# Loads and statistics of the third channel group, and the 11x11 taps, moved to earlier jobs

## The diff under test

- The 11x11 taps are laid out, summed and split during job 0 (before: jobs 1 to 3), and the buffers of the second layer's matrices are cleared during job 0 (before: 1). The taps are stored to HBM at job 1 (before: 4), and the first two second-layer matrices are loaded at job 2 (before: 5 and 6).
- Halves 4 and 5 of x are loaded at jobs 2 and 3 (before: 7 and 9). The third group's first normalisation is at job 8 (before: 12), so its channels are measured at jobs 4, 4, 5, 5, 6, 7 (before: 8, 8, 9, 10, 11, 11). One channel of the fourth group is measured at job 18 (before: 16).
- ScalarE gathers, and VectorE takes the moments of, a first-layer normalisation later within the job.
- At jobs 37 to 39 GpSimd clears the two late matrix buffers one before and one after other work, ScalarE copies the middle of job 39 later, and VectorE takes the moments after the output.
- For the first two jobs VectorE makes the low part of x before the differences.

```diff
--- before.py
+++ after.py
@@ -192,7 +192,7 @@
 
 
 
-NORM1_AT = {g: AT[(FIRST, g, 0)] - AHEAD - (1 if g == 1 else 2) for g in range(1, GROUPS)}
+NORM1_AT = {g: AT[(FIRST, g, 0)] - AHEAD - {1: 1, 2: 6, 3: 2}[g] for g in range(1, GROUPS)}
 NORM2_AT = {g: AT[(FIRST, g, CG - 1)] + (1 if g == 0 else 2) for g in range(GROUPS)}
 NORM_AT = {**{(FIRST, g): n for g, n in NORM1_AT.items()}, **{(SECOND, g): n for g, n in NORM2_AT.items()}}
 NORMS = [(FIRST, 0)] + sorted(NORM_AT, key=lambda x: NORM_AT[x])
@@ -203,7 +203,7 @@
 
 SPREAD = NORMS[1:]
 
-MEASURED_AHEAD = {1: (2, 2, 2, 1, 1, 1), 2: (4, 4, 3, 2, 1, 1), 3: (10, 8, 6, 4, 2, 1)}
+MEASURED_AHEAD = {1: (2, 2, 2, 1, 1, 1), 2: (4, 4, 3, 3, 2, 1), 3: (10, 6, 6, 4, 2, 1)}
 MEASURED_AT = {}
 for g, n in NORM1_AT.items():
     for c in range(CG):
@@ -213,7 +213,7 @@
 STORED_AT = {}
 for h in range(2, X_HALVES):
     STORED_AT.setdefault(AT[(SECOND, h // 2, CH * (h % 2) + CH - 1)] + 2, []).append(h)
-LOADED_AT = {1: [2], 2: [3], 7: [4], 9: [5]}
+LOADED_AT = {1: [2], 2: [3, 4], 3: [5]}
 LAST = GROUPS - 1
 assert X_RING == 2 * LAST
 CHANNEL_STORED_AT = {AT[(SECOND, 0, c)] + 2: c for c in range(CG)}
@@ -628,22 +628,20 @@
                                 load_second(sp, N_EARLY + b, BAND_ORDER)
                     elif next_in_block(k) is not None:
                         load_second(sp, next_in_block(k), BAND_ORDER)
-                if n == 4:
+                if n == 1:
+                    sp.wait_ge(padded1_stored, 16 * 9)
+                for h in LOADED_AT.get(n, []):
+                    if h == X_RING - 2:
+                        sp.wait_ge(padded2_stored, 16 * 2)
+                        sp.wait_ge(toep2_zeroed, 1)
+                        for k in range(T_RING):
+                            load_second(sp, k, BAND_ORDER)
+                    load_x(h)
+                if n == 1:
                     sp.wait_ge(w2_lo_ready, 2)
                     for e, size in enumerate((f2.plane, size2)):
                         sp.dma_start(padded2[:, e * f2.plane:e * f2.plane + size], padded2_tile[QUARTER * e:QUARTER * e + C, 0:size]
                                      ).then_inc(padded2_stored, 16)
-                if n == 5:
-                    sp.wait_ge(padded2_stored, 16 * 2)
-                    sp.wait_ge(toep2_zeroed, 1)
-
-                    load_second(sp, 0, BAND_ORDER)
-                if n == 6:
-                    load_second(sp, 1, BAND_ORDER)
-                if n == 1:
-                    sp.wait_ge(padded1_stored, 16 * 9)
-                for h in LOADED_AT.get(n, []):
-                    load_x(h)
                 if n in CHANNEL_LOADED_AT:
                     c = CHANNEL_LOADED_AT[n]
                     h, at = 2 * LAST + c // CH, c % CH
@@ -742,18 +740,21 @@
                                         ).then_inc(residual_added, 1)
 
             for n in range(len(JOBS)):
+                def clear(b):
+                    pool.wait_ge(conv_done, FIRST_JOBS[-2] + 1)
+                    nc.gpsimd.memset(toep1[:, 0, b * f2.block:(b + 1) * f2.block].bitcast(F32), 0.0).then_inc(idle_cleared, 1)
+
+                if n == LAST_FIRST:
+                    clear(0)
                 for k in transposed_during(n):
                     differences(k)
-                if n == LAST_FIRST:
-
-                    pool.wait_ge(conv_done, FIRST_JOBS[-2] + 1)
-                    for b in range(LATE_BLOCKS):
-                        nc.gpsimd.memset(toep1[:, 0, b * f2.block:(b + 1) * f2.block].bitcast(F32), 0.0).then_inc(idle_cleared, 1)
+                if n == 0:
+                    nc.gpsimd.memset(toep2[:].bitcast(F32), 0.0).then_inc(toep2_zeroed, 1)
+                    pool.wait_ge(toep2_zeroed, 1)
                 if not adds_on_vector(n):
                     add_residual(n)
-                if n == 1:
-                    nc.gpsimd.memset(toep2[:].bitcast(F32), 0.0).then_inc(toep2_zeroed, 1)
-                    pool.wait_ge(toep2_zeroed, 1)
+                if n == LAST_FIRST:
+                    clear(1)
 
         @block.scalar
         def _(act):
@@ -941,15 +942,18 @@
 
             for n in range(len(JOBS)):
                 spread = NORMS_AT[n]
-                if not copied_ahead(n):
+                if not copied_ahead(n) and n != LAST_FIRST + 2:
                     copy_middle(n)
                 if n + AHEAD in JUST_NORMED:
                     normalise(n + AHEAD)
                 for x in spread:
-                    if x[0] == FIRST:
+                    if x[0] == FIRST and waits_for_own(n):
                         gather(*x)
                 if n + AHEAD + 1 not in JUST_NORMED:
                     normalise(n + AHEAD + 1)
+                if n == 0:
+                    lay_taps2()
+                    high_taps2()
                 if copied_ahead(n + 1):
                     copy_middle(n + 1)
                 if waits_for_own(n):
@@ -964,8 +968,12 @@
                 else:
                     high_inner(n + AHEAD)
                     for x in spread:
+                        if x[0] == FIRST:
+                            gather(*x)
                         deviation(*x)
                     high_outer(n + AHEAD)
+                    if n == LAST_FIRST + 1:
+                        copy_middle(n + 1)
                     if n > 0 and is_first(n - 1):
                         statistics2(n - 1)
                 for x in spread:
@@ -973,10 +981,6 @@
                 for x in NORMS_AT.get(n + 1, []):
                     if x[0] == SECOND and x[1] > 0:
                         gather(*x)
-                if n == 1:
-                    lay_taps2()
-                if n == 2:
-                    high_taps2()
 
         @block.vector
         def _(dve):
@@ -1180,8 +1184,8 @@
             normalisation(FIRST, 0)
             for n in range(AHEAD):
                 transpose_in(n)
+                low_inner(n)
                 differences(n)
-                low_inner(n)
                 low_outer(n)
 
             for n in range(len(JOBS)):
@@ -1198,8 +1202,11 @@
                         statistics1(g, c)
 
                 spread = NORMS_AT[n]
+                after_sums = [x for x in spread if is_nested(n) and x == (SECOND, 0)]
+                after_low = [x for x in spread if is_nested(n) and x[0] == FIRST]
+                after_out = [x for x in spread if n > LAST_FIRST]
                 for x in spread:
-                    if x != (SECOND, 0):
+                    if x not in after_sums + after_low + after_out:
                         moments(*x)
 
                 def inverses():
@@ -1211,9 +1218,8 @@
                     inverses()
                     low_outer(ahead)
 
-                if n == 2:
+                if n == 0:
                     sum_taps2()
-                if n == 3:
                     low_taps2()
                 if copied_ahead(n):
                     outputs(n)
@@ -1229,13 +1235,19 @@
                     measure()
                 elif is_nested(n):
                     combine(n)
-                    if (SECOND, 0) in spread:
-                        moments(SECOND, 0)
+                    for x in after_sums:
+                        moments(*x)
+                    assert not after_low or holder < n
                     if left and holder < n:
                         low_inner(ahead)
-                        inverses()
+                        for x in after_low:
+                            moments(*x)
+                        if not after_low:
+                            inverses()
                         if n + 3 in transposed_during(n):
                             transpose_in(n + 3)
+                        if after_low:
+                            inverses()
                     outputs(n)
                     transpose_out(n)
                     if left and holder < n:
@@ -1246,6 +1258,8 @@
                 elif n > LAST_FIRST:
                     outputs(n)
                     transpose_out(n)
+                    for x in after_out:
+                        moments(*x)
                     if left:
                         low_inner(ahead)
                         inverses()
```

## The program it belongs to

```python
def reference(x, w1, bias, coord, radius, weights):          # x: (32, 192, 56, 56), float32
    k2 = kernels_11x11(coord, radius, weights)               # 4 points give each channel's 11x11 taps
    x = x + depthwise_conv(group_norm(x), w1, pad=15) + bias # 31x31 taps, one filter a channel
    x = x + depthwise_conv(group_norm(x), k2, pad=5)         # 11x11 taps
    return x

def group_norm(v, G=32, eps=1e-05):                          # 6 channels a group, over channels and pixels
    m, s = mean(v), var(v)
    return (v - m) / sqrt(s + eps)
```

## Baseline

| | |
|---|---|
| time, median of 3 runs | 488.44 us (485.87 to 489.99) |
| the profiled execution's own time | 485.85 us |
| its span, slowest core | 484.2 us (cores: 481.4 to 484.2) |
| PE busy | 424.1 us, 88% |
| DVE busy | 402.9 us, 83% |
| POOL busy | 311.9 us, 64% |
| ACT busy | 282.1 us, 58% |
| HBM read, written | 73.34 MB, 12.40 MB |
| chain that ended last | PE 35%, SyncE's queue 16%, DVE 15%, issue 14%, ACT 7%, POOL 7%, DMA 5% |

### Profiler output for the unedited kernel

How to read it: one execution, slowest core, us unless ns; L and a number is a source line. 1 busy time by engine, 2 the same in 40 slices (tenths; PEclk the granted TensorE clock), 3 DMA queues, 4 the chain that set the end, 5 groups by cost and what they waited for, 6 DMA issues and landing times.

```text
span 484.2 us, 9355 instructions; the slowest of 8 cores (481.4 to 484.2 us)
## 1 busy us (share of the span) xinstructions
PE 424.1 (88%) x3096; PEld 402.7 (83%) x3096; DVE 402.9 (83%) x451; ACT 282.1 (58%) x498; POOL 311.9 (64%) x199
## 2 busy tenths in 40 slices
PE   0079999988988996999999997999999998878984
PEld 0069999988987996999899996999999998766773
DVE  5774479786769968999999998999999957869996
ACT  6351545768566555747765568486666453785530
POOL 9675384577567736688779776778777753813330
PEclk9999999999899998899999999899999998989998
DMA  7696969999999998999999999999979920361522
GB/s 189 153 205 157 240 182 173 206 201 204 192 222 185 214 207 198 225 188 217 217 207 222 192 218 183 189 254 188 181 138 245 193 48 3 69 198 31 173 117 114
DMA packets 124932, 86.36 MB, mean 178 GB/s; under 512 B 68452, under 2 KB 120804, under 8 KB 123732
## 3 DMA queue, kind: packets, MB, share of 16 engines
q1 hardware_dynamic: 124456, 85.74, 84.3%
q10 hardware_dynamic: 428, 0.02, 0.1%
HBM read 73.34 MB, written 12.40 MB: 177 GB/s over the span
## 4 chain that ended last, share of the span: by engine, by line
PE 35%; SPq 16%; DVE 15%; issue 14%; ACT 7%; POOL 7%; DMA 5%; DVEq 0%; ACTq 0%; POOLq 0%
PE acc L1298 35%; SPq L556 15%; DMA raw<-x 5%; DVE xt L1074 3%; DVE acc L1104 3%; POOL xt L731 2%; DVE raw L1125 2%; DVE x_lo L1084 1%; DVE yt L1115 1%; POOL xt L724 1%; DVE x_lo L1089 1%; ACT images L772 1%; POOL xt L728 1%; DVE part L1062 1%; POOL raw L741 1%
## 5 line engine op out<-in xcount | busy, mean ns | idle before, releaser
L1298 PE MATMUL acc<-x_hi,toep 128*112 128x224 f32 (+3 forms) x2064 | 413.5, 299 | 53.4 <-DVE x_lo L1084 40.4
L1298 PEld LDWEIGHTS acc<-x_hi,toep 128*112 128x112 f32 x2064 | 327.8, 186 | 70.0 <-issue 60.8
L1298 PE MATMUL acc<-x_lo,toep 128*112 128x224 f32 (+4 forms) x1032 | 309.2, 300 | 0.0
L1298 PEld LDWEIGHTS acc<-x_lo,toep 128*112 128x112 f32 x1032 | 192.4, 186 | 4.4
L798 ACT ACTIVATE x_hi<-xt 128x960 fp32r<-128x960 f32 (+1 forms) x48 | 57.7, 1203 | 71.4 <-POOL xt L729 59.3
L731 POOL TENSOR_TENSOR xt<-xt 128x960 f32<-128x960 f32 x24 | 54.4, 2266 | 59.8 <-DVE xt L1074 57.9
L724 POOL TENSOR_TENSOR xt<-xt 128x960 f32<-128x960 f32 x20 | 45.3, 2264 | 66.6 <-DVE xt L1074 66.6
L741 POOL TENSOR_TENSOR raw<-yt,raw 128x896 f32<-128x896 f32 x24 | 73.9, 3078 | 22.1 <-DVE yt L1115 21.6
L1089 DVE TENSOR_TENSOR x_lo<-xt,x_hi 128x960 fp32r<-128x960 f32 (+1 forms) x48 | 78.8, 1642 | 11.0 <-ACT x_hi L798 11.0
L772 ACT ACTIVATE images<-raw,norm 128x896 f32<-128x896 f32 x48 | 55.4, 1154 | 38.6 <-DVE xt L1074 36.4
L1104 DVE TENSOR_TENSOR acc<-acc,yt 128x896 f32<-128x896 f32 x48 | 51.8, 1079 | 19.3 <-PE acc L1298 17.6
(11 more groups left out here) (86 smaller groups left out, 198.8 us busy)
## 6 DMA issues: line engine op xcount, KB each, us to landing
toep<-padded SPq DMA_DIRECT2D x20, 460.0 KB
toep<-padded SPq DMA_DIRECT2D x24, 368.0 KB
toep<-padded SPq DMA_DIRECT2D x20, 390.0 KB
toep<-padded SPq DMA_DIRECT2D x24, 312.0 KB
out<-raw SPq DMA_DIRECT2D x5, 1344.0 KB, 6.1
toep<-padded SPq DMA_DIRECT2D x20, 310.0 KB
toep<-padded SPq DMA_DIRECT2D x24, 248.0 KB
toep<-padded SPq DMA_DIRECT2D x48, 117.0 KB
```

Source lines behind the costliest of these rows:

```text
L1298: last = nc.tensor.matmul(dst, matrix(n, w, part), src[:, cols].rearrange("p (j b) -> p j b", b=B), start=(m == matrices[0][0] and part == ...
```

## Expected

The prediction took DMA transfers to bound the kernel up to 200 us. Gains of 11.7 us less 6 us of new waiting gave near 6 us gained, so 482.5 us, range 475 to 489 us.

## On the chip

New time over old: 1.0066, so slower.

The changed kernel takes 491.01 us (median of 17 runs, 489.1 to 493.98) against 487.6 us for the kernel before beside it. The ratio is 1.0066, with a 95% interval of 1.0045 to 1.0087, so it is slower by 0.66%, about 3.2 us. A ratio here goes by the executions within 1.5% of their kernel's shortest, with both halves of the chip alike, and where that leaves out many of a kernel's executions the text gives the median of all beside it. In the profiled execution (491.21 us) the slowest core's span is 489.4 us against 484.2. The mean over the eight cores is 485.9 us against 482.8, both worked out from the cores' spans.

The account below looks back on a forecast made before the run.

Parts of the forecast that it names:

- The late half 5 of x costs TensorE time from 150 to 200 us: From 150 to 200 us: loading half 5 early removes 5.81 us of idle time and 3.5 us of slow clock.
- The sum: Whole kernel: 11.7 us won less 6 us of new waiting, near 6 us gained.
- The 1.84 us of idle time at 108 us are won as well: From 108 to 120 us, with DMA engines full: TensorE's 1.84 us of idle time goes.
- Only 3.7 us of transfer time are empty from 60 to 72 us: From 60 to 72 us: DMA share is 0.69, so 3.7 us of transfer time are free for the moved loads.
- TensorE waits 5 to 7 us at jobs 4 and 5: At jobs 4 and 5: their matrices are delayed, and TensorE waits 5 to 7 us that it didn't wait before.
- The clock at jobs 4 and 5: At jobs 4 and 5: the forecast gain counted no clock loss; only the rival had the clock falling, without a size.
- The rival: Jobs 4 and 5: matrices queue behind 13.4 us of x, TensorE waits 14 us, clock falls, 492 us; no chance given.
- the 1% that had 0.33: Whole kernel: a time within 1% of the kernel before, given a chance of 0.33.
- After 200 us nothing changes, and half a microsecond comes from the lead-in and the order at jobs 37 to 39: After 200 us: no change expected; low part first in the lead-in and order at jobs 37 to 39: about 0.5 us won.

## Review

### Why the prediction was wrong

The main cause of the slower time: too many bytes are put in front of the matrices that TensorE multiplies by. A job is the convolution of one channel by one layer, and its matrices, like x, come by one DMA queue. Halves 4 and 5 of x (2.75 MB, the third group of channels) and the first two second-layer matrices (0.75 MB) are loaded ahead of the first-layer matrices of jobs 4 and 5, where the DMA engines have little room: in the kernel before their busy share is 0.69 from 60 to 72 us and 1.02 or more from there to 120 us. Those matrices land later, and TensorE waits for them: 12.1 us at the starts of jobs 4 and 5 on the slowest core, where it waited for nothing before. Taking either load out makes the kernel faster again. With the loads, the measuring and the normalisation of the third group put back, job 5 started on TensorE at 93.0 us instead of 105.5, and the kernel took 487.84 us in the median of ten executions, 0.999 of the kernel before beside it (0.989 by the four shortest), instead of 1.007. With the two second-layer matrices alone put back, and both halves of x still early, it took 486.77 us, 0.9945 of the kernel before. So neither load alone makes the kernel slower than before; both together do.

- *The late half 5 of x costs TensorE time from 150 to 200 us.* Right in kind. In jobs 13 and 14 the changed kernel wins back 7 us. It keeps them with the third group measured and normalised as late as before (job 15 at 212.0 us against 211.5), so the load's arrival is the cause. The sum had 5.81 us of idle time and 3.5 us of slow clock for this stretch. Of the 5.81 us only 3.91 were the gap behind half 5; the other 1.9 were a wait for matrices. The clock did rise from 0.93 to 1.00, but the idle time only fell to 5.09 us: new waits came in, 3.5 us for the low part of x and 1.3 us for VectorE's transpose among them.
- *The 1.84 us of idle time at 108 us are won as well.* They weren't. That was the wait for job 7's matrices. It fell from 2.02 to 0.96 us, but TensorE came to it 11.5 us later, and its waits for matrices from 76 to 200 us rose from 6.6 to 14.0 us in all.
- *Only 3.7 us of transfer time are empty from 60 to 72 us.* Right: the share there rose from 0.69 to 0.98.
- *TensorE waits 5 to 7 us at jobs 4 and 5.* This is the step that failed. On the slowest core it waited 6.82 and 5.27 us, 12.1 us in all, on the seven others 6.6 to 10.6 us, and 9.2 us in the mean of the eight. The prediction had the transfers at 13.4 us for x, and knew that the second-layer matrices came on top and that 3.7 us were free, which leaves about 10 us and more; it took half of that, without a row for it, as if the rest would be made up. The rest wasn't. Two kernels with the second-layer matrices early and the normalisation at job 12 differ in the place of the two halves alone. With both early, job 9 started 9.8 us later in the mean of the eight cores (153.6 us against 143.8), close to 13.4 less 3.7 us. On the slowest cores it was 160.0 us against 146.5, which is 13.5 us.
- *The clock at jobs 4 and 5.* The sum had no term for it. After each of the two waits the granted clock was 0.50 for some microseconds. From 84 to 120 us TensorE took 27.94 us for 224 matmuls; at the 0.1026 us each of the kernel before from 84 to 96 us (12.00 us for 117) that is 23.0 us. So by this estimate 4 to 5 us went to the clock on the slowest core, whose mean clock there was 0.81; on the others it was 0.86 to 0.92.
- *The rival: the matrices of jobs 4 and 5 queue behind all of x, TensorE waits 14 us, its clock falls, 492 us.* This is what happened, at 12.1 us and 491.01 us. It had no chance of its own; a time 0.66% longer is within the 1% that had 0.33.
- *After 200 us nothing changes, and half a microsecond comes from the lead-in and the order at jobs 37 to 39.* The first holds to about a microsecond: on VectorE the outputs were 6.29 us behind at job 16 and 5.42 at job 36. The order at jobs 37 to 39 gave nothing: 5.42 us behind at job 36 and 5.47 at job 40. TensorE's first job started at 26.5 us for 27.5 on the slowest cores, and 0.7 us sooner in the mean of the eight, but the cores of one kernel lie 1.5 us apart there, so the lead-in isn't settled.

The loads behave as one line. Both halves were also put behind the matrices of jobs 4 and 5 rather than ahead of them, with the second-layer matrices at their old place. Job 4 was then on time, jobs 5 to 8 waited 16.7 us for matrices on the slowest core, and the time was 489.25 us. The Trainium skill, "DMA: Bandwidth & Descriptors", section "Two DMAs through the same engine are not ordered", says that within one queue of one DMA engine the descriptors start in order. The trace agrees: the matrices issued from 85.94 us, right behind half 5, were the ones that came 5.27 us late. It is the transfer of the halves that counts, and not their issuing: SyncE's queue spent 0.57 and 1.33 us on issuing the two.

Why one half costs nothing here: the third group's normalisation waits for half 5 either way. Loaded at job 9, it holds job 15 at 203.5 us, and what delays the jobs before by less than that gap is free. With half 4 alone loaded early (484.34 us, 0.988 of the kernel before), job 8 was 7.5 us later than with neither, and job 15 was not later at all. Loading half 5 early too takes this gate away, but as long as the second-layer matrices stand there as well, it makes each matrix late by more than the gate ever cost: job 15 then starts at 212.0 us.

What stays open: the taps and second-layer matrices put early, the early low part and the reorderings together, with both halves of x at their old place, make the kernel 0.1% faster by the median of all ten executions and 1.1% by the four shortest, and these were not taken apart. The trace of the run with the second-layer matrices put back shows 2 us of the 4 us that it gained over the changed kernel. For these matrices transfer and issuing aren't told apart: SyncE's queue spent 9.32 us on issuing them, and at 205 GB/s their 0.75 MB take 3.7 us. Nor is it settled why normalising at job 8 rather than 12 costs 0.5% by the ratios.

### What to carry to other kernels

A transfer moved out of a full stretch gains only if it goes into one with room for it: count the empty transfer time there, and charge every byte over it, at the stretch's own rate, to the next transfer that an engine waits for. In the mean of the cores that came to 9.8 us here, and on the slowest core, which the metric goes by, to 13.5 us. Then add what TensorE's clock takes after such a wait. Add up everything that is moved there: here 2.75 MB or 0.75 MB could be moved alone, and the two together could not. And before a late load is moved, see how far the work ahead of its gate could slip without harm: one half of x could be moved at no cost.

### What the runs showed of the hardware

The clock after a short wait. In stretches of 2 us on the slowest core of the changed kernel, from the wait for job 4's matrices on:

```profile
84.00:86.00 2.00, 0.00 (x0) 0.00 (x0) 1.63 (x1) 0.80 (x2) 2.00 (x3) 0.50 1.26 149
86.00:88.00 2.00, 1.21 (x6) 1.24 (x7) 1.20 (x3) 1.82 (x6) 2.00 (x1) 0.50 1.22 218
88.00:90.00 2.00, 2.00 (x13) 2.00 (x12) 1.77 (x1) 1.36 (x5) 0.15 (x1) 0.50 1.14 237
90.00:92.00 2.00, 2.00 (x18) 2.00 (x18) 0.00 (x0) 0.00 (x0) 0.00 (x0) 0.82 1.12 248
92.00:94.00 2.00, 2.00 (x21) 2.00 (x21) 0.00 (x0) 1.36 (x3) 0.00 (x0) 1.00 1.08 293
```

After 6.82 us of nothing TensorE works at 0.50 of its clock, which is 1.2 GHz, with 13 matmuls in 2 us, and is back at 2.4 GHz, with 21, by 92 us. The Trainium skill, "TensorE: Matmul & The Clock Gate", section "Part 1: The HAM clock gate", has 1.2 GHz as the idle state that activity releases; the trace agrees, with 0.50 at 86 to 90 us and 1.00 from 92 us.

The cores don't wait alike for the same program: for matrices from 76 to 200 us, 7.9 us (core 1) to 14.0 us (core 3) after the change, where it was 4.8 to 6.6 before. The core with the longest wait, core 3, set the time of this execution. In the 17 executions of the changed kernel seven different cores were the slowest at least once.
